# Attention scores of a pair of heads in the two row halves of the array, with q split on all 128 rows at once

## What was changed

The hi and lo parts of q are stored in two matrices, each with both heads of a tile in its two halves. The split is one ScalarE and one VectorE instruction on 128 rows per query tile, where it was two of each on 64 rows. A pair of heads is scored in six products of 64 rows, hi by hi, lo by hi, hi by lo, the first head in the upper half of the rows and the second in the lower, in turn; the two heads of a pair write different banks. The order of the heads in the banks changes accordingly, and the maxima are written with another stride.

```diff
-        self.q2 = at("q_hi_lo", 50, [P, HEADS, N], F32R)
+        self.qh = at("q_hi", 50, [P, QT, N], F32R)
+        self.ql = at("q_lo", 66, [P, QT, N], F32R)
...
-        return k // (n // 2), k % (n // 2) * (t + 1) * P
+        return k % 2, k // 2 * (t + 1) * P
...
-            for k in range(n):
-                i, col = head_place(u, k)
-                g, bank = (first + k) // (HEADS // KV), score_bank(u) + i
-                q, w = m.q2[:, first + k, t * P:(t + 1) * P], (t + 1) * P
-                pe.matmul(ps[:, bank, col:col + w], q, m.k2h[:, g, 0:w], start=True, stop=False)
-                last = pe.matmul(ps[:, bank, col:col + w], q, m.k2l[:, g, 0:w], start=False, stop=True)
+            w, tok = (t + 1) * P, slice(t * P, (t + 1) * P)
+            for k in range(0, n, 2):
+                c = (first + k) // 2
+                g, col = c // 2, head_place(u, k)[1]
+                for part, (q, key) in enumerate(((m.qh, m.k2h), (m.ql, m.k2h), (m.qh, m.k2l))):
+
+                    for i in range(2):
+                        rows = slice(i * HD, (i + 1) * HD)
+                        last = pe.matmul(ps[:, score_bank(u) + i, col:col + w], q[rows, c, tok], key[rows, g, 0:w],
+                                         start=part == 0, stop=part == 2)
...
-            for i in range(2):
-                own = slice(i * HD, (i + 1) * HD)
-                other = slice((1 - i) * HD, (2 - i) * HD)
-                if kind == "q":
-                    act.activation(m.q2[own, 2 * c + i, :], src[own, :], ACT.Copy).then_inc(q_hi, 1)
-                else:
+            if kind == "q":
+                act.activation(m.qh[:, c, :], src[:, :], ACT.Copy).then_inc(q_hi, 1)
+            else:
...
-                if kind == "q":
-                    dve.wait_ge(q_hi, 2 * (j - 2) + i + 1)
-                    last = dve.tensor_tensor(m.q2[other, 2 * c + i, :], src[own, :],
-                                             m.q2[own, 2 * c + i, :].bitcast(F32), ALU.subtract)
-                else:
+            if kind == "q":
+                dve.wait_ge(q_hi, j - 1)
+                last = dve.tensor_tensor(m.ql[:, c, :], src[:, :], m.qh[:, c, :].bitcast(F32), ALU.subtract)
+            else:
...
+            heads = m.anb[:, slot, 0:n].rearrange("p (h b) -> p b h", b=2)
...
-            dve.tensor_reduce(m.anb[:, slot, 0:n].rearrange("p (b h) -> p b h", b=2), scores, AX, ALU.max,
+            dve.tensor_reduce(heads, scores, AX, ALU.max,
```

More of the change, by code:

```diff
@@ L1265, in split_hi @@
             src = m.qc[j % 2]
-            for i in range(2):
-                own = slice(i * HD, (i + 1) * HD)
-                other = slice((1 - i) * HD, (2 - i) * HD)
-                if kind == "q":
-                    act.activation(m.q2[own, 2 * c + i, :], src[own, :], ACT.Copy).then_inc(q_hi, 1)
-                else:
+            if kind == "q":
+                act.activation(m.qh[:, c, :], src[:, :], ACT.Copy).then_inc(q_hi, 1)
+            else:
+                for i in range(2):
+                    own = slice(i * HD, (i + 1) * HD)
+                    other = slice((1 - i) * HD, (2 - i) * HD)
                     act.activation(m.k2h[own, 2 * c + i, :], src[own, :], ACT.Copy).then_inc(k_hi, 1)
```

## The program it belongs to

```python
q = (x @ Wq + bq).reshape(b, s, NQ, D)      # NQ = 16 heads of D = 64
k = (x @ Wk + bk).reshape(b, s, NKV, D)     # NKV = 4 heads of keys
v = (x @ Wv + bv).reshape(b, s, NKV, D)
q = _rotary(q)
k = _rotary(k)
qg = q.reshape(b, s, NKV, g, D)
logits = jnp.einsum('bqhgd,bkhd->bhgqk', qg, k) * scale
logits = jnp.where(causal, logits, jnp.float32(-1e+30))
w = jax.nn.softmax(logits, axis=-1)
out = jnp.einsum('bhgqk,bkhd->bqhgd', w, v).reshape(b, s, NQ * D)
return out @ Wo + bo
```

## Baseline

| What | Before |
|---|---|
| Time, median of 3 runs | 794.1 us (792.78 to 794.44) |
| Time of the profiled execution | 794.72 us |
| Span in that profile | 792.9 us |
| TensorE products (PE) | 762.3 us busy, 96% |
| TensorE weight loads (PEld) | 636.1 us |
| VectorE (DVE) | 495.2 us, 62% |
| ScalarE (ACT) | 421.1 us, 53% |
| GpSimd (POOL) | 322.5 us, 41% |

### Its profile

One profiled execution on the slowest core, in us unless ns is written; L12 is line 12 of the kernel. 1 busy time (PEld: TensorE's weight loads), 2 busy tenths in 40 slices (PEclk: granted clock), 3 DMA queues, 4 the chain that ended last, 5 costly groups with the idle time before them and its releaser, 6 DMA issues. The chain is left out here.

```text
span 792.9 us, 10499 instructions
## 1 busy us (share of the span) xinstructions
PE 762.3 (96%) x3766; PEld 636.1 (80%) x3766; DVE 495.2 (62%) x717; ACT 421.1 (53%) x701; POOL 322.5 (41%) x251
## 2 busy tenths in 40 slices
PE   4999999999999999999999979999899999999988
PEld 3887888888888888777787769998778888888876
DVE  5324444464455444898875898863434798989952
ACT  4536555455545554667515466652222487788830
POOL 2475454465545743599321339947002000000002
PEclk9999999999999999999999999999999999999999
DMA  8553322332323311461211050020006699999923
GB/s 320 172 140 99 91 95 80 107 107 84 101 81 107 106 54 46 167 224 43 107 38 69 1 212 1 1 106 2 1 1 209 252 342 407 369 371 378 388 87 113
DMA packets 25762, 112.63 MB, mean 142 GB/s; under 512 B 3440, under 2 KB 4720, under 8 KB 18288
## 3 DMA queue, kind: packets, MB, share of 16 engines
q1 hardware_dynamic: 23888, 105.69, 37.9%
q0 software_dynamic: 1824, 6.29, 2.3%
HBM read 105.68 MB, written 6.29 MB: 141 GB/s over the span
## 5 line engine op out<-in xcount | busy, mean ns | idle before, releaser
L755 DVE TENSOR_TENSOR partial_max<-partial_max,banks 128x512 f32<-128x512 f32 x60 | 41.2, 686 | 147.1 <-PE banks L461 147.1
L684 POOL TENSOR_TENSOR ctxT_lo<-ctxT,ctxT_hi 128x512 fp32r<-128x512 f32 x64 | 82.7, 1293 | 89.5 <-ACT ctxT_hi L567 89.4
L1001 DVE TENSOR_TENSOR piece_lo<-piece,piece_hi 128x2048 fp32r<-128x2048 f32 x48 | 109.0, 2287 | 11.9 <-ACT piece_hi L991 11.8
L684 POOL TENSOR_TENSOR ctx_lo<-ctx,ctx_hi 128x512 fp32r<-128x512 f32 x64 | 84.4, 1318 | 74.7 <-ACT ctx_hi L571 74.5
L459 PE MATMUL banks<-g_hi,ctxT_hi 128*128 128x512 f32 x256 | 100.9, 394 | 3.5 <-DVE g_lo L838 2.5
L991 ACT ACTIVATE piece_hi<-piece 128x2048 fp32r<-128x2048 f32 x48 | 91.9, 1919 | 23.0 <-DMA piece<-in_pieces 22.9
L504 PE MATMUL banks<-probsT_hi,ctx_hi 128*128 128x512 f32 x256 | 100.8, 394 | 0.6 <-issue 0.4
L460 PE MATMUL banks<-g_hi,ctxT_lo 128*128 128x512 f32 x256 | 100.6, 393 | 0.0
L461 PE MATMUL banks<-g_lo,ctxT_hi 128*128 128x512 f32 x256 | 100.4, 392 | 0.0
L506 PE MATMUL banks<-probsT_lo,ctx_hi 128*128 128x512 f32 x256 | 99.7, 390 | 0.0
L505 PE MATMUL banks<-probsT_hi,ctx_lo 128*128 128x512 f32 x256 | 99.6, 389 | 0.0
(11 more groups left out here) (245 smaller groups left out, 1760.0 us busy)
## 6 DMA issues: line engine op xcount, KB each, us to landing
piece<-in_pieces SPq DMA_DIRECT2D x54, 1024.0 KB, 7.1
ctxT<-in_ctxT SPq DMA_DIRECT2D x32, 512.0 KB, 3.7
ctx<-in_ctx SPq DMA_DIRECT2D x32, 512.0 KB, 3.3
w_qv<-in_W_qv SPq DMA_DIRECT2D x4, 1024.0 KB, 5.6
sorted_rows<-blank SPq DMA_DIRECT2D x8, 256.0 KB, 4.5
w_q<-in_Wq SPq DMA_DIRECT2D x1, 2048.0 KB, 7.4
w_o<-in_Wo SPq DMA_DIRECT2D x1, 2048.0 KB, 8.2
sorted_tokens<-sorted_rows POOLq DMA_DIRECT2D x2, 1024.0 KB, 7.1
```

Of the source, the lines that this page charges most:

```text
L684: return pool.tensor_tensor(out, raw, hi.bitcast(F32), ALU.subtract)
L755: dve.tensor_tensor(part, part, ps[:, score_bank(n), :], ALU.max).then_inc(maxed, 1)
L1001: eng.tensor_tensor(lo[:, :, :], raw[:, :, :], hi[:, :, :].bitcast(F32), ALU.subtract).then_inc(self.lo_made[n % self.SLOTS], 1)
```

## A guess before measuring

VectorE bounds the stretch before the unit loop, TensorE the loop. Splits save 1.7 us and products 5.4, changes cost about 4; some 3 us remain, giving 791.2 us, between 787.0 and 799.0.

## On the chip

About level: a run takes 0.24% more time than it did.

The changed kernel took 796.13 us, the median of 20 runs (791.39 to 798.96), beside 794.24 us for the kernel before (20 runs, 792.28 to 795.78). The ratio is 1.0024, with a 95% interval of 1.0013 to 1.0034: about 0.24% slower. The profiled execution took 793.86 us, with a span of 792.1 us.

What follows compares the result with a forecast made beforehand.

Steps and rivals of the forecast that it cites:

- weight loads that stay one at a time: Score products: 192 starts at no less than 0.11 us take 21 us, no gain, kernel near 796.4; three in ten.
- The splits: Query tiles, VectorE-bound stretch before the unit loop: two to three subtractions, say 1.7 us, come off the path.
- Two halves side by side: Score products: the two row halves overlap, so three slots replace four; full overlap given one chance in two.
- The worth of the slots: Score products: today's 128 take 22 us; three slots in place of four make that 5.4 us less.
- the middle widths: Score products: spacing at the two middle widths, interpolated between 0.11 us at 128 columns and 0.23 at 512.
- The changes of mode: TensorE, twice in each of 24 units: whole/half row changes lose half of 0.17 us overlap; 48 cost about 4 us.

## Afterwards

### Why the prediction was wrong

The forecast was 791.2 us with one chance in two of faster; the kernel became 0.1 to 0.24% slower in two comparisons, the second of them not clear of its noise. The 796.13 us lie near the 796.4 of the forecast's rival, weight loads that stay one at a time, but by chance: the loads of the two halves overlap. The main cause of the outcome: each unit of scores makes the array change from whole rows to half rows and back, and such a pair of changes costs 0.35 us. In the 19 units behind TensorE's last long wait for other engines, that took back everything else. A kernel with the same three slots per pair of heads in whole rows, hence no change (it leaves out part of the computation), had units of 2.51 and 3.35 us (2.87 and 3.71 changed) and took 787.4 us.

- **The splits.** Forecast: 1.7 us off the path where VectorE sets the pace. With the new split alone the last turning of a unit came 2.4 us sooner; the kernel took 0.9967 of before, part of which may be a higher granted clock (median 0.9975 against 0.9945). Right in mechanism, somewhat low in size: TensorE's two waits there shrank from 5.5 to 3.7 us, and the rest lies in the tiles before.
- **Two halves side by side.** Forecast as likeliest: three slots for four. Right. A pair of half-row products starts 0.11, 0.18 or 0.23 us after the pair before, at 128, 384 and 512 columns, just like a single product of whole rows. Single-file loads, the rival, would have needed twice 0.11 us at 128 columns.
- **The worth of the slots.** Forecast: 5.4 us, over all 24 units. (The slot that goes is that of lo by lo, which the two whole-row products of the kernel before include.) Measured, by three against four whole-row products: 3.7 us at the last turning, so this term too was mis-sized, by 1.7 us. Five of the units are scored ahead of TensorE's last long wait for the exponentials (3.5 us before, 2.6 us after the change). Their slots are worth 1.1 us, but with three products the scores behind that wait began only 0.2 us sooner than with four (468.97 and 469.18 us): the wait takes up most of it. Another 0.3 us are the middle widths, interpolated as 0.15 and 0.19 us and measured as 0.12 and 0.18.
- **The changes of mode.** This is the step that failed most: "if a change loses half of this overlap of 0.17 us, 48 changes cost about 4 us". The half was a guess that no row carried. Measured: about 0.35 us for two changes, some 0.17 each, as much as the whole overlap. On the way into half rows the value products take 0.17 us longer to the first score, and that score is 0.02 us slower; the way back costs 0.09 us from the last scores to the turning and 0.06 us in the turning. That the cost lies in the changes and not in the half-row products was shown by moving the third term of the scores between the two halves of a unit's turning. With the same products but four changes, a unit at 512 columns took 4.05 us in place of 3.71, while the same move in whole rows cost nothing there (3.59 and 3.58). By the last turning the changes cost 6.15 us against whole rows, 2.2 us more than forecast, though only 38 of the 48 lie behind the long wait. The Trainium skill, "TensorEngine Tiling (Array Packing)", Key Properties, says that "Changing tiling mode (not just tile) drains the TensorE". The trace fits: the loss of 0.17 us equals the part of a 0.28 us product that lies behind the next one's start. It does not prove an empty array, since by the rows, whose ends are modelled, the last value product still ends 0.07 us behind the first half-row start (501.82 + 1.50 and 503.25 us). The rows of weight loads show that loads which began 0.18 us ahead of the turning begin with it after half rows; whether the array must empty or only the load may not run ahead, no run here tells apart.

The sum at the last turning is then -2.4 - 3.7 + 6.15 = 0.0 us: the last turning of a unit starts at 533.73 us in the changed kernel and at 533.69 before. (The three are steps from one kernel's trace to the next, so that they add up is no further proof; the proof lies in the lengths of the units.) What remains, 0.8 to 1.9 us in the medians, lies outside the attention's own work at full clock and is not settled; the changed kernel's own profiled run was 0.9 us faster than that of before (793.86 and 794.72 us, at a mean clock of 0.996 and 0.993). The changed kernel's runs spread further than those of before and follow the granted clock, from 791.39 us at a mean of 0.998 to 798.96 at 0.989. But at an equal mean clock of 0.996 it was still slower, 794.58 against 793.17 us in medians of five runs, so the clock is not all of it. A second trace of it had 6.8 us at the lower clock behind the idle time ahead of the loop where its first had 3.4, and lost 1.4 us of the loop by it. Whether half-row products make such longer stretches more frequent was not shown: two of the four traces with half-row products had one, none of the four with whole rows.

### What to carry to other kernels

Row halves give the full factor of two in slots here, but a change between whole and half rows costs about 0.17 us. Count the changes, not only the products: a visit of three pairs at 512 columns saved one slot of 0.23 us and paid 0.35 us for coming and going. By these prices, an estimate, a visit has to save two slots of 512 columns to pay. So packing small contractions should pay where many such products stand together, or where the neighbours are in the same mode, which was not run here; this loop, which goes back to whole-row work after three to six pairs, lost what it had saved. Splitting two heads in one instruction of 128 rows costs what one of 64 rows costs (683 and 686 ns on VectorE). It cannot be had by itself as it stands, though: the kernel that showed its 2.4 us alone adds the scores of two heads together, because with q stored in this way a product of 128 rows sums over both.

### What was not expected of the hardware

- A change between whole and half rows costs about as much as the whole overlap of neighbouring products, 0.17 us: on entry 0.17 to 0.18 us, at 512 columns as at 384 (16 value products take 1.88 us to the next score with half rows, 518.14 to 520.02, and 1.70 with whole rows, 522.07 to 523.77), some 0.15 us on the way back, and the same for a second pair of changes within one unit (0.34 us).
- Weight loads of the two row halves overlap fully as well: at 128 columns two loads and two products together start 0.11 us after the pair before, the distance of one whole-row product.
- Behind 2.6 us of idle TensorE the granted clock fell to the lower level for 3.4 us in one run of the same program and for 6.8 us in another, which cost 1.4 us. In a kernel of whole-row products, with a part of the scores moved into the turning, it stayed at 1.00 behind an idle time of 2.7 us.
